# Order of squarings, factors and transposes in a state-space stage, and settling two groups at a time

## The edit

Settling: GpSimd's chain handles two groups at once, VectorE normalises two groups after two statistics, and eight instead of four groups of x are held. State space: three groups of squarings after each of the first ten batches; the factors after batch 10; two transposes after each of batches 11 to 14; ScalarE's reads in the same order.

```diff
-    XS, SETS = 4, 4
+    XS, SETS, PAIR = 8, 4, 2
 ...
-            for g in range(groups):
-                pool.wait_ge(mv_ready, START + g + 1)
-                link(pool.tensor_scalar(veps[:, :], var, LN_EPS, None, ALU.add))
-                link(pool.tensor_tensor(rstd[:, :], veps[:, :], c["power"][:, :], ALU.pow))
+            power = c["power"][:, :].unsqueeze(1).broadcast_to([P, PAIR, TILES])
+            for g in range(0, groups, PAIR):
+                of, now = slice(g % XS, g % XS + PAIR), slice(g, g + PAIR)
+                pool.wait_ge(mv_ready, START + g + PAIR)
+                link(pool.tensor_scalar(veps[:, :, :], var, LN_EPS, None, ALU.add))
+                link(pool.tensor_tensor(rstd[:, :, :], veps[:, :, :], power, ALU.pow))
 ...
-            for s in range(groups + 2):
+            for s in range(groups + PAIR):
                 if s < groups:
                     statistics(s)
-                if s >= 2:
-                    normalise(s - 2)
+                if s >= PAIR and s % PAIR == PAIR - 1:
+                    for g in range(s - 2 * PAIR + 1, s - PAIR + 1):
+                        normalise(g)
 ...
                 for b in range(BATCH):
                     project(b)
-                    for level, g in steps[2 * b:2 * b + 2]:
+                    for level, g in steps[3 * b:3 * b + 3]:
                         square(level, g)
-                wait_read(pe, q, ("Q", 4, len(groups) - 1))
-                bk = begin(("O",))
 ...
-                for n in range(8):
-                    pe.wait_ge(v_spread, START + len(groups) * q + (2 * n + 1) // 3 + 1)
-                    bk = begin(("R", n))
 ...
+                    if b == 10:
+                        vectors()
+                    if 11 <= b < 15:
+                        turned(2 * b - 22)
+                        turned(2 * b - 21)
```

More of the change, by code:

```diff
@@ L1211, in settle @@
         scale = sb("scale", [P, XS, TILES])
[L1212 to L1215, removed]
+        veps = sb("veps", [P, PAIR, TILES])
+        rstd = sb("rstd", [P, PAIR, TILES])
+        square = sb("square", [P, PAIR, TILES])
+        lowered = sb("lowered", [P, PAIR, TILES])
         ps = ctx.enter_context(nc.psum_tensor("n_ps", [P, 2 * SETS, 512], F32))
@@ L1248, in link @@
                 pool.wait_ge(chain, START + done[0])
-            for g in range(groups):
-                mean, var = mv[:, g % XS, :, 0], mv[:, g % XS, :, 1]
-                pool.wait_ge(mv_ready, START + g + 1)
-                link(pool.tensor_scalar(veps[:, :], var, LN_EPS, None, ALU.add))
-                link(pool.tensor_tensor(rstd[:, :], veps[:, :], c["power"][:, :], ALU.pow))
[L1255 to L1263, removed]
+            power = c["power"][:, :].unsqueeze(1).broadcast_to([P, PAIR, TILES])
@@ new lines, in _ @@
+            for g in range(0, groups, PAIR):
+                of, now = slice(g % XS, g % XS + PAIR), slice(g, g + PAIR)
+                mean, var = mv[:, of, :, 0], mv[:, of, :, 1]
+                pool.wait_ge(mv_ready, START + g + PAIR)
+                link(pool.tensor_scalar(veps[:, :, :], var, LN_EPS, None, ALU.add))
+                link(pool.tensor_tensor(rstd[:, :, :], veps[:, :, :], power, ALU.pow))
+                link(pool.tensor_tensor(square[:, :, :], var, rstd[:, :, :], ALU.mult))
+                link(pool.tensor_tensor(square[:, :, :], square[:, :, :], rstd[:, :, :], ALU.mult))
+                link(pool.tensor_scalar(square[:, :, :], square[:, :, :], EPS, None, ALU.add))
+                link(pool.tensor_tensor(scale[:, of, :], square[:, :, :], power, ALU.pow))
+                pool.tensor_tensor(scale[:, of, :], scale[:, of, :], rstd[:, :, :], ALU.mult)\
+                    .then_inc(scale_ready, PAIR)
+                link(pool.tensor_tensor(lowered[:, :, :], mean, rstd[:, :, :], ALU.mult))
+                pool.tensor_scalar(gain[:, now, :], rstd[:, :, :], 1.0, None, ALU.add)
+                link(pool.tensor_scalar(shift[:, now, :], lowered[:, :, :], -1.0, None, ALU.mult))
@@ L1575, in square, with vectors, turned @@
                         last.then_inc(ring_full, 1)
-                steps = [(level, g) for level in range(5) for g in range(len(groups))]
-                for b in range(BATCH):
-                    project(b)
-                    for level, g in steps[2 * b:2 * b + 2]:
-                        square(level, g)
-                wait_read(pe, q, ("Q", 4, len(groups) - 1))
-                bk = begin(("O",))
[L1584 to L1592, removed]
-                for n in range(8):
+                def vectors():
+                    wait_read(pe, q, ("Q", 4, len(groups) - 1))
+                    bk = begin(("O",))
+                    for p in range(NPAIR):
+                        last = pe.matmul(ps[:, bk, p * CHUNK:(p + 1) * CHUNK], at[:, p, :], pw[:, p, P:],
+                                         start=True, stop=True)
+                    last.then_inc(ring_full, 1)
+                    bk = begin(("K",))
+                    for p in range(NPAIR):
+                        last = pe.matmul(ps[0:8, bk, p * CHUNK:(p + 1) * CHUNK], bb[:, p, :], pw[:, p, P:],
+                                         start=True, stop=True)
+                    last.then_inc(ring_full, 1)
+                def turned(n):
                     pe.wait_ge(v_spread, START + len(groups) * q + (2 * n + 1) // 3 + 1)
@@ L1598, in _ @@
                     last.then_inc(ring_full, 1)
+                steps = [(level, g) for level in range(5) for g in range(len(groups))]
+                for b in range(BATCH):
+                    project(b)
+                    for level, g in steps[3 * b:3 * b + 3]:
+                        square(level, g)
+                    if b == 10:
[3 more added lines that the diff above has]
+                        turned(2 * b - 21)
                 pe.wait_ge(ut_ready, START + BATCH * (q + 1))
@@ L1681, in squared, with vectors, turned @@
                         last.then_inc(act_read, 1)
+                def vectors():
+                    full(act, q, ("O",))
+                    act.activation(wo[:, :, :].rearrange("p i n -> p (i n)"), ps[:, bank(("O",)), :], ACT.Copy)\
+                       .then_inc(act_read, 1)
+                    full(act, q, ("K",))
+                    act.activation(k_sb[:, :, :].rearrange("p i n -> p (i n)"), ps[0:8, bank(("K",)), :], ACT.Copy)\
+                       .then_inc(act_read, 1)
+                def turned(n):
+                    full(act, q, ("R", n))
+                    act.activation(rbd[:, 4 * n:4 * n + 4, :].rearrange("p i n -> p (i n)"), ps[:, bank(("R", n)), :],
+                                   ACT.Copy).then_inc(act_read, 1)
                 steps = [(level, g) for level in range(5) for g in range(len(groups))]
```

## The program it belongs to

```python
x = x + _L0_attn_b_ref(_layernorm(x, axis=-1), norm_w, Win, b_in, conv_w, conv_b, A, Bm, Cm, Wout, b_out)
# x: (16, 512, 256); 512 channels, 16 states a channel
h = _rmsnorm(x, norm_w)
u = h @ Win + b_in
u = conv1d(u, conv_w, taps=4, causal, per channel) + conv_b
def step(hc, u_t):
    hc = jnp.einsum('bdr,drs->bds', hc, A) + u_t[:, :, None] * Bv[None]
    y = jnp.einsum('bds,ds->bd', hc, Cv)
    return (hc, y)
y = scan(step, zeros, u)
return y @ Wout + b_out + res
```

## The kernel as it stood

| what | value |
|---|---|
| time, median of 3 runs | 3153.87 us (3153.81 to 3155.76) |
| the profiled execution: its time, its span | 3158.15 us, 3156.4 us |
| PE busy | 2827.4 us (90%) |
| DVE busy | 1754.0 us (56%) |
| ACT busy | 1553.8 us (49%) |
| POOL busy | 1659.9 us (53%) |
| PE busy, 1700 to 1800 us, with the granted clock | 43.15 us, 0.61 |
| PE busy, 2000 to 2100 us, with the granted clock | 93.83 us, 0.95 |

### One profiled run, no edit

The page is one execution under the profiler, slowest core; times in us unless marked ns, Lnnn a source line. Parts: engine busy times, 40 slices in busy tenths (PEclk is TensorE's granted clock), DMA queues, the critical chain, the costliest instruction groups (busy, mean ns, idle before and its releaser), DMA issues. The chain is left out here.

```text
span 3156.4 us, 54412 instructions
## 1 busy us (share of the span) xinstructions
PE 2827.4 (90%) x20256; PEld 2086.0 (66%) x20256; DVE 1754.0 (56%) x3600; ACT 1553.8 (49%) x2715; POOL 1659.9 (53%) x1998
## 2 busy tenths in 40 slices
PE   5999999999999999499997369999999689599998
PEld 2455555555555555389997358788887678489997
DVE  1557767767767767344443644656656447334443
ACT  3666666666666664145443254544445155245443
POOL 5556666666666661267775703030303047567775
PEclk9999999999999998699999589999999889699999
DMA  4741111111111101145442640514242178445442
GB/s 145 214 143 35 35 35 35 35 35 35 35 35 35 35 33 47 59 158 181 154 156 83 204 145 22 167 44 147 65 124 87 58 236 264 149 166 165 168 147 89
DMA packets 216871, 331.48 MB, mean 105 GB/s; under 512 B 37207, under 2 KB 125401, under 8 KB 215120
## 3 DMA queue, kind: packets, MB, share of 16 engines
q1 hardware_dynamic: 195920, 274.18, 28.6%
q0 software_dynamic: 16384, 45.99, 3.8%
q10 hardware_dynamic: 4352, 8.39, 0.8%
HBM read 206.70 MB, written 126.44 MB: 106 GB/s over the span
## 5 line engine op out<-in xcount | busy, mean ns | idle before, releaser
L397 POOL TENSOR_SCALAR a_e<-a_e 128x512 f32<-128x512 f32 x640 | 404.0, 631 | 114.5 <-ACT a_e L706 64.4
L706 ACT ACTIVATE a_e<-a_ps 128x512 f32<-128x512 f32 x640 | 330.2, 604 | 229.6 <-PE a_ps L498 229.0
L925 DVE TENSOR_TENSOR a_weight<-a_ps,keep 128x512 int32<-128x512 int32 x640 | 396.6, 682 | 83.0 <-PE a_ps L523 83.0
L1131 PE MATMUL e_ps<-e_w_halves,e_hT 128*128 128x256 f32 x3072 | 376.1, 284 | 0.0
L1131 PEld LDWEIGHTS e_ps<-e_w_halves,e_hT 128*128 128x128 f32 x3072 | 370.6, 192 | 0.2
L1116 PE MATMUL e_ps<-e_rowsT,e_w_halves 128*128 128x512 f32 x1536 | 360.4, 394 | 4.2 <-DVE e_rowsT L1164 4.2
L700 ACT ACTIVATE a_weight<-a_weight 128x2048 f32<-128x2048 f32 x160 | 305.4, 1909 | 106.2 <-DVE a_weight L925 106.2
L1151 ACT ACTIVATE e_ps<-e_ps,e_b 128x512 f32<-128x512 f32 x256 | 169.5, 662 | 372.9 <-PE e_ps L1116 359.7
L1116 PEld LDWEIGHTS e_ps<-e_rowsT,e_w_halves 128*128 128x128 f32 x1536 | 290.4, 191 | 64.6 <-issue 5.0
L1170 DVE TENSOR_TENSOR e_hT<-e_ps,e_hT 128x512 fp32r<-128x512 f32 x256 | 176.9, 691 | 214.8 <-ACT e_hT L1153 214.8
L1437 POOL TENSOR_TENSOR s_tbd<-s_qv,head_of 128x384 f32<-128x384 f32 (+1 forms) x48 | 47.6, 1022 | 470.7 <-ACT s_qv L1680 470.3
(11 more groups left out here) (244 smaller groups left out, 5482.3 us busy)
## 6 DMA issues: line engine op xcount, KB each, us to landing
e_w<-in_w SPq DMA_DIRECT2D x64, 1024.0 KB, 10.5
rows<-a_row SPq DMA_DIRECT2D x8, 4128.0 KB, 30.7
e_rows<-rows SPq DMA_DIRECT2D x32, 1032.0 KB, 5.1
s_hb<-hT SPq DMA_DIRECT2D x64, 512.0 KB, 4.1
yT<-s_yts SPq DMA_DIRECT2D x64, 256.0 KB, 2.4
o_yT<-yT SPq DMA_DIRECT2D x16, 1024.0 KB, 7.2
a_x<-in_x SPq DMA_DIRECT2D x16, 512.0 KB, 4.6
a_xres<-in_x SPq DMA_DIRECT2D x16, 512.0 KB, 4.3
```

What stands on the lines that cost most here:

```text
L397: pool.tensor_scalar(unit, unit, HIGH, LOW, ALU.min, ALU.max).then_inc(clip_step, 1)
L706: act.activation(e_ring[:, G % E_RING, r, :], ps[:, unit_no["E", n, g, r] % BANKS, :], ACT.Exp, scale=0.25).then_inc(exp_done, 1)
L925: dve.tensor_tensor(w_ring[:, G % W_RING, r, :].bitcast(I32), ps[:, unit_no["W", n, g, r] % BANKS, :].bitcast(I32), keep[:, KEEP[g % 5], : ...
L1131: last = pe.matmul(ps[:, 6 + t % 2, 0:D], hT[:, a, j, t * P:(t + 1) * P], w2_halves[:, b, j, :], start=((a, b, j) == terms[0]), stop=((a, ...
```

## Forecast, written ahead of the run

The prediction took VectorE to become settling's limit and to end each state-space quarter's stretch, starved by TensorE's early squarings. Its sum was 3153.9 - 15 (settling) + 37 (state space) = 3176 us, range 3160 to 3188.

## Timing with the edit

The kernel needs nearly the same time, 0.43% more.

| | before | after |
|---|---|---|
| time, median of 5 runs | 3155.76 us (3153.81 to 3156.64) | 3169.06 us (3166.68 to 3170.56) |
| ratio after/before, 95% interval | | 1.0043 (1.0029 to 1.0058) |
| the profiled execution: time, span | 3158.15 us, 3156.4 us | 3166.68 us, 3164.9 us |
| first projection of the state space, in the span | 1840.18 us | 1818.14 us |
| a quarter, first projection to first response | 77.9, 79.1, 78.9, 78.9 us | 85.9, 87.1, 87.1, 87.1 us |

The change costs 13 us in the medians, the sum of two larger parts of opposite sign. In the profiled executions, which lie 8.5 us apart, the state space begins 22 us earlier, 1.2 us of which lie ahead of settling (VectorE's first statistics start at 1737.34 instead of 1738.58 us).

The account below looks back on a forecast made before the run.

Parts of the forecast that it names:

- both halves: Settling in pairs, forecast at -15 us, and the new order in the state space, forecast at +37 us.
- it would start batch 10 58 us after the quarter's first projection: State space: ten projections and 37 us of squarings come first, so VectorE starts batch 10 12 us later, starved.
- Settling, forecast at -15 us: Settling: one GpSimd chain for two groups removes VectorE's waits, up to 23 us; some 8 us come back.
- the ceiling of 23: Settling: VectorE's waits of 1.46 us for GpSimd's chain, 16 times, the most that pairing could remove.
- Contention moved, not kept: State space, batches 10 and 11: the big spread moves there, VectorE still critical; only 2 or 3 us of contention vanish.
- the slack: State space: VectorE's starved time in a quarter, 12 us, into which 2 or 3 us of contention fall.
- where 9 had been said: State space: net growth of a quarter, +9 us, after 12 us starved and 2 or 3 us less contention.
- The first quarter, forecast at +10 us: State space, first quarter: about +10 us, since the big spread hardly touched VectorE there before.
- That moving the transposes saves nothing: State space: TensorE's transposes, moved forward, save nothing, since TensorE waits for VectorE anyway.
- The way to the other side: VectorE keeps pace, three quarters end about 5 us earlier; with settling 3124 us; faster by over 0.2%: chance 0.09.
- The forecast's view of the last batch: State space, before: the last batch's three steps took 8.67 us instead of 2.29 beside a GpSimd spread of 7.61 us.

## Looking back

### Why the prediction held, and which of its terms were mis-sized

Measured were 3169.06 us against 3155.76 before; 3176 had been forecast, slower, with a range of 3160 to 3188. The direction held, and so did the signs of both halves: settling alone gave -19.8 us where -15 had been forecast, the new order in the state space alone +35.0 us where +37 had been. Three terms had a wrong size, and one step failed in the first quarter.

In a quarter of the state space TensorE projects batches 0 to 15, ScalarE hands each on, and VectorE does three convolution steps and a transpose of it; the stretch ends when TensorE can begin the responses. The big spread is GpSimd's spread of the factor O over s_obd.

**The main cause.** Three squarings a batch make TensorE's stretch of ten batches 54.0 us long, where VectorE needs about 4.2 us a batch. VectorE waits for the projections, and afterwards still has batches 10 to 15 to do at its own pace; in the last three quarters it ends the stretch in both orders, in the first only in the new one. The forecast said that it would start batch 10 58 us after the quarter's first projection instead of 45.6; it started after 57.3 us (2048.67 against 1991.35). With three squarings a batch, but factors and transposes left where they had been, the kernel took 3163.94 us, 28.5 us more than with settling in pairs alone (3135.47 us). And with 0.53 us a batch taken from VectorE in batches 0 to 9, the ratio to before stayed 1.0043: in these batches VectorE's own work costs nothing.

**Settling, forecast at -15 us: mis-sized.** Alone it gave -19.8 us. The forecast took off 8 us from the ceiling of 23 for the wider pow and the deeper pipeline. The pow did grow, from 1.04 to 1.66 us, yet two groups take 6.00 us instead of 2 x 4.57, which is 1.57 us less a group: GpSimd's chain for a pair, with the longer pow, just fits into the time that VectorE needs for the pair. It fits without a reserve, since GpSimd starts a chain 0.08 us after the last one ended, so VectorE is not the only limit, as had been forecast. Only the ends were paid for, with waits of 1.29 and 3.24 us.

**Contention moved, not kept: mis-sized.** The forecast had the whole big spread cost VectorE its time again in batches 10 and 11, and only 2 or 3 us of contention vanish into the slack. In the second quarter 4.4 us of contention vanished: the excess of VectorE's convolution steps over the 2.29 us that a batch's three steps take undisturbed fell from 9.0 to 4.6 us, since about half of the spread ran while VectorE transposed or waited 2.12 us for projection 11. That wait is the cost the forecast left out: projection 11 stands behind the factors, 4.6 us of TensorE's time (2047.08 to 2051.70 us). The two errors nearly cancel, and the quarter grew by 8.1 us where 9 had been said. That the rest of the contention counts in full was shown by holding the spread back until VectorE had finished: 13.7 us less than the full change, 3155.39 us, and the second quarter shorter by 3.3 us, as batch 11's steps were (2.32 instead of 5.62 us).

**The first quarter, forecast at +10 us: mis-sized,** +8.05 us. Before the change it was TensorE that ended this stretch: the first response came at 1918.04 us, VectorE's last batch had ended at 1912.48. After the change VectorE's last batch ends 85.7 us after the first projection instead of 72.3, 13.4 us later, of which the 5.6 us by which it used to be early hide a part: 7.8 us are left, and 8.05 were measured. The quarter also paid after the stretch: its block of responses took 16.27 instead of 14.08 us, after an idle time of TensorE of 9.08 instead of 1.11 us. The new order of the state space alone, with settling as before, cost 35.0 us, forecast 37.

**That moving the transposes saves nothing** held, but the reason, that TensorE waits for VectorE anyway, failed in the first quarter, where TensorE did not wait for VectorE before the change. In the second quarter TensorE waits for VectorE's last batch in both orders (4.9 us before, 9.06 after), so work taken from behind the loop only lengthened this wait. With factors and transposes put back behind the loop the second quarter took 87.16 us against 87.14, the first 83.93 against 85.91, and the whole kernel 5.1 us less: the move had a cost of its own, which the forecast did not have.

**The way to the other side,** VectorE keeping its pace under three squarings, failed at its first condition: VectorE waited 12.1 us for projections in the second quarter.

The forecast's view of the last batch, 8.67 us for steps that take 2.29 because of GpSimd's spread of 7.61 us, held. With settling in pairs, the old order and the spread held back the steps took 2.29 us, and the kernel 3117.02 us, 18.5 us less than without the hold. The Trainium skill, "SBUF — State Buffer", section "Who interferes with whom", states that a VectorE instruction with two SBUF inputs contends with a GpSimd instruction that reads SBUF, and that one with at most one SBUF input, outside the 2-port modes, does not. The traces agree: scalar_tensor_tensor, with two inputs, took 8.67 us for three beside the spread instead of 2.29, while the transposes of its result, with one input, took 1.06 to 1.09 us beside the spreads of the second quarter, within the 1.04 to 1.10 us that they took elsewhere.

### What to carry to other kernels

Where two engines share a pipeline at nearly the same pace, as here with 4.2 us a batch each, filler work of one has to be dosed by the other's pace: the same total, put in early, starves the other engine, and the time is not given back when that engine ends the stretch. Before moving work off a tail, read which engine's last item ends it, in each stage by itself; if another engine does, the move buys only more waiting. Place a long GpSimd operation that reads SBUF where VectorE is idle or runs instructions with one input, not beside its two-input steps.

### What the runs showed of the hardware that was not expected

Holding back one GpSimd instruction pair a quarter, in the old order with settling in pairs, paid twice: 11 us in the stretches up to the first response, and 6.9 us in the blocks of responses, through TensorE's clock. The second quarter's responses and the windows at their start, with settling in pairs and the old order (columns of the windows: window, length, busy time of PE, PEld, DVE, ACT and POOL with counts, granted clock, DMA share, GB/s):

```profile
2060.10 17.11 PE L1611 MATMUL s_ps<-s_ut,s_rbd 128*128 128x256 f32 x64 [4.71 <-DVE s_ut L1743]
```

```profile
2060.00:2062.00 2.00, 1.90 (x5) 1.54 (x6) 1.29 (x3) 0.00 (x0) 0.48 (x1) 0.50 0.00 0
2062.00:2064.00 2.00, 2.00 (x6) 1.64 (x5) 0.00 (x0) 0.08 (x1) 2.00 (x1) 0.50 0.00 0
2064.00:2066.00 2.00, 2.00 (x6) 1.55 (x6) 0.00 (x0) 0.52 (x1) 2.00 (x1) 0.50 0.00 0
2066.00:2068.00 2.00, 2.00 (x11) 1.70 (x10) 0.00 (x0) 0.60 (x1) 2.00 (x1) 0.93 0.00 0
```

and with the spread held back besides, a window ahead of the responses and one at their start:

```profile
2050.00:2052.00 2.00, 2.00 (x33) 1.90 (x30) 1.97 (x3) 0.79 (x2) 0.00 (x0) 0.50 0.30 105
...
2057.00:2059.00 2.00, 2.00 (x11) 1.74 (x11) 0.00 (x0) 0.24 (x1) 2.00 (x2) 1.00 1.42 174
```

After an idle time of 4.71 us TensorE ran at 0.50, the lower of its two levels (1.2 GHz), for about 6 us, five or six instructions in 2 us; after 1.13 us it stayed at 1.00 (2.4 GHz), with eleven. The block of 64 instructions took 17.11 and 14.08 us. A longer idle time did not cost more: after 9.06 us, with the full change, it took 16.09. So the extra 4 us of idle time that the change put there cost no further clock in the last three quarters, only in the first one, where TensorE had hardly stood idle before. Idle time is not all that goes ahead of the lower level: with the spread held back the clock stood at 0.50 from 2050 to 2052 us too, and TensorE was busy throughout, with 33 small instructions (the factor K and the first transposes).
